# Two transformer layers on eight cores: query weights folded beside x, denominators ahead of values, context products later, leaf parts on GpSimd, other dummies

## Chip, cores and metric

The kernel runs on the 8 cores of one Trainium2 chip. Each core works on one batch element and shares nothing with the others. The metric is the device time in microseconds of the slowest core, from launch to end. A profile shows one execution. Its span runs from the first to the last instruction of a core; some 2 us of the measured time lie around it.

Engines: TensorE (PE; its weight loads are PEld), VectorE (DVE), ScalarE (ACT), GpSimd (POOL) and SyncE (SP), which only issues transfers. TensorE runs at one of two levels, 1.2 or 2.4 GHz. "Dummies" are products of zeros that nobody reads; they keep TensorE working in waits.

## What is computed

Per core x is 128 tokens by 128 features, and the context 120 rows by 128. Every matrix is fp32.

```python
x = x + L0_xattn(values=ctx, keys=ctx, queries=layernorm(x))   # 16 heads of 8; Wq, Wk, Wv are 8x8, shared by all heads
x = x + L0_ffn(layernorm(x))      # 16 routed experts, top 4 of a softmax gate, gelu, and 2 shared experts
x = x + L1_xattn(layernorm(x), ctx, mask)   # one head of 128, masked keys
x = x + L1_ffn(layernorm(x))
# L0_xattn:  softmax(q k^T / sqrt(128)) v, heads joined, @ Wo.T + bo
# L0_ffn:    sum over top-4 experts of gate * down(gelu(up(x))) + shared experts
# L1_xattn:  softmax(where(mask, Q K^T / sqrt(128), -1e9)) V @ Wo + bo
# L1_ffn:    three hard routing trees q, k, v (15 nodes, 16 leaves, hidden 64, ReLU),
#            then softmax(q k^T / sqrt(128)) v over the tokens
```

The output is the last x.

## The kernel before, in words

Every engine has its own program, written out by hand in order; semaphores tie them together (`wait_ge` ahead of an instruction, `then_inc` behind it). An engine runs its instructions strictly in that order, so whatever stands behind a waiting instruction waits too. Nothing is looped over tiles; one 128x128 token block goes through all four stages. The eight PSUM banks carry other names in each stage.

**Start.** ACT's queue issues the transfers of packx (x transposed, and the bias bo) and of x; SP's queue issues the head weights and packk (context transposed and a 4-column pattern), waits for packx, and then issues all the rest one after another (L211 to L223): packb, packc, down0, mask, maskT, up0, leafb, half, w1, w2. TensorE runs six dummies 512 columns wide, then FOLD (L610), which makes Wq Wk^T repeated over the heads; DVE cuts that to its diagonal blocks (`bd`, L402) with a pattern that GpSimd builds. XC0 (L615) centres x; XQ (L619) makes the queries in the keys' space; RB0 (L563, `spread`) spreads rstd of x over the partitions. Narrow dummies of 128 columns stand between them. DVE takes the statistics of x (L404 to L408), and GpSimd takes rstd by a power (L257).

**Attention 0.** `scores` (L568) makes four groups of four heads; DVE takes row maxima (negmax, L414). `scoresT` (L575) makes the transposed scores, `less_max(j)` (L582) takes the maxima off, ACT takes the exponential of each group (probT, L316). `denominators(j)` and `values(j)` (both L590, four products of 32 columns each) sum over the keys. DVE takes the reciprocal (L422) and the normalized output onT (L425). L665 and L666 multiply onT by Wv-Wo products that were made beforehand (CVO_P, L640 and L652) and add them to x in X1 and, transposed, XT1; the parts with x itself are there already (L659 to L661).

**Experts.** ACT squares X1 (L328), GpSimd takes rstd1 (`rstd_of(1)`, L233), TensorE spreads it (RB1). LOG (L673) is the router; `moe_up(RAW)` (L684) runs two chunks on unnormalized x ahead of rstd, the others on x1nT (L394). DVE picks the top four and forms the gate (L430 to L447), which is transposed (L701). L707 is the shared expert, L712 the routed ones, eight chunks.

**Context products for attention 1** don't depend on the tokens: keys and values of the context (L647), Wq centred (L649, and ACT's copy aqc, L330), and from those L669, L670, L674, L675 and L703, with ACT's copies between them. They stand in TensorE's order among attention 0 and the experts.

**Layer 2** (attention 1): x2 (L473), its statistics, rstd2, scores S1 (L725), the transposed masked scores (L731, L735), the exponential p1T (L363), the mixing products (L738 to L740). ACT takes the masks from maskT (L324, L325), GpSimd from mask (L282, L283).

**Leaf network and last attention**: w1 products (L746), w2 products (L774), scores L800, output L808 and DVE's out_sb (L551). The bias table of the leaves is split into three bf16 parts (lpart, lres); DVE makes them (L466, L468, L489), ACT one (L356).

## Time and profile before

| | |
|---|---|
| time, median of 3 runs (lowest to highest) | 50.21 us (49.98 to 50.41) |
| the profiled execution's own time | 50.58 us |
| its span, slowest core (core 4) | 48.6 us |
| spans of cores 0 to 7 | 44.9, 46.7, 44.6, 48.1, 48.6, 46.2, 48.2, 47.8 us |
| busy on core 4: PE, DVE, ACT, POOL | 87%, 48%, 39%, 30% |
| chain that ended last, by engine | PE 80%, DVE 5%, ACT 4%, issue 3%, POOL 1% |
| the same by line, the largest | L746 12%, L774 11%, L558 (dummies) 11% |
| transfers | 5.47 MB, mean 113 GB/s |

The chain is followed back from the last instruction: at each step to what released it, or to the instruction ahead of it on its engine. In a list of it each line has its start, its length and what ran, "x8" being the number of instructions; an fp32 product counts as two. Busy shares are averages over stages with different limits; what a stage is worth is read from the chain there. Times in lists are us from the span's start.

### The profile page before, as it was taken

The numbers are of one execution on the slowest core, as the hardware profiler recorded it, in microseconds if no ns is written. First come the engines' busy times: TensorE is split into PE (matmuls) and PEld (weight loads), VectorE is DVE, ScalarE is ACT, GpSimd is POOL, SyncE is SP. The second block draws the span as 40 slices with busy tenths as digits, with TensorE's granted clock in tenths as the row PEclk, the third lists the DMA queues.
The fourth block names the chain that finished last, engine by engine and source line by source line (L and its number), as shares of the span: only waits on it lengthen the run. The fifth ranks groups of instructions, "written<-read, shape, count | busy, mean of one in ns | idle before, by whom it ended". The sixth has DMA issues, their size and how long they took to land.

```text
span 48.6 us, 984 instructions; the slowest of 8 cores (44.6 to 48.6 us)
## 1 busy us (share of the span) xinstructions
PE 42.5 (87%) x362; PEld 32.4 (67%) x362; DVE 23.4 (48%) x67; ACT 18.9 (39%) x56; POOL 14.4 (30%) x40
## 2 busy tenths in 40 slices
PE   1999899999899999697999989999999999996300
PEld 1318666688667748686996434688899999993100
DVE  0001902395020282268998655554989695821200
ACT  0640250004469911346999423000080999025000
POOL 3870089800000000659000190034009099100000
PEclk9999999999999999999999999999999999999999
DMA  0447997399999989870000000000000000000010
GB/s 0 71 61 179 250 251 218 81 342 290 328 354 303 354 307 395 293 283 40 10 13 0 0 0 7 0 0 0 0 7 0 0 0 0 0 0 0 13 52 2
DMA packets 2028, 5.47 MB, mean 113 GB/s; under 512 B 607, under 2 KB 1383, under 8 KB 1767
## 3 DMA queue, kind: packets, MB, share of 16 engines
q1 hardware_dynamic: 1735, 5.28, 35.9%
q10 hardware_dynamic: 288, 0.13, 1.0%
q8 instruction: 3, 0.05, 0.4%
q14 instruction: 2, 0.02, 0.1%
HBM read 5.34 MB, written 0.07 MB: 111 GB/s over the span
## 4 chain that ended last, share of the span: by engine, by line
PE 80%; DVE 5%; ACT 4%; issue 3%; POOL 1%; DVEq 0%
PE bank L746 12%; PE bank L774 11%; PE bank L558 11%; PE bank L590 5%; PE bank L684 5%; PE bank L568 4%; PE bank L712 4%; PE bank L575 4%; PE bank L582 3%; PE bank L563 2%; PE bank L619 2%; PE bank L610 1%; PE bank L647 1%; ACT probT L316 1%; POOL rstd L233 1%
## 5 line engine op out<-in xcount | busy, mean ns | idle before, releaser
L558 PE MATMUL bank<-zero 128*128 128x128 f16 (+1 forms) x40 | 9.4, 350 | 1.0 <-DVE zero L396 1.0
L233 POOL TENSOR_TENSOR rstd<-ve,minushalf 128x1 f32<-128x1 f32 x3 | 1.7, 571 | 18.0 <-ACT square L328 10.1
L558 PEld LDWEIGHTS bank<-zero 128*128 128x128 f16 x40 | 4.1, 121 | 2.8 <-issue 1.5
L301 POOL TENSOR_TENSOR hid<-biased,taken 128x512 f32<-128x512 f32 x3 | 3.9, 1299 | 4.3 <-ACT biased L373 4.3
L373 ACT ACTIVATE biased<-bank,pc 128x128 f32<-128x128 f32 x8 | 2.3, 367 | 6.2 <-PE bank L746 6.2
L316 ACT ACTIVATE probT<-bank 120x512 f32<-120x512 f32 x4 | 2.3, 597 | 5.4 <-PE bank L582 5.4
L746 PE MATMUL bank<-x3nT,w_sb 128*128 128x128 f32 x32 | 4.2, 280 | 0.0
L746 PEld LDWEIGHTS bank<-x3nT,w_sb 128*128 128x128 f32 x32 | 3.8, 192 | 0.1
L774 PE MATMUL bank<-hid,w_sb 128*128 128x128 f32 x32 | 3.8, 277 | 0.0
L774 PEld LDWEIGHTS bank<-hid,w_sb 128*128 128x128 f32 x32 | 3.7, 192 | 0.0
L414 DVE TENSOR_REDUCE negmax<-bank 128x4 bf16<-128x480 f32 x4 | 2.4, 650 | 1.5 <-PE bank L568 1.5
L575 PEld LDWEIGHTS bank<-xqn,ctxpad 32*120 32x120 f32 x32 | 2.0, 319 | 0.9 <-issue 0.5
L398 DVE TENSOR_TENSOR ctxpad<-pk 128x480 f32<-128x480 f32 x1 | 0.7, 659 | 3.7 <-DMA pk<-in_packk 3.7
L373 ACT ACTIVATE biased<-scaled,pc 128x128 f32<-128x128 f32 x8 | 2.4, 405 | 0.0
L774 PE MATMUL bank<-w_sb,hid 128*128 128x128 f32 x16 | 2.3, 276 | 0.0
L684 PE MATMUL bank<-x1nT,up_sb 128*128 128x128 f32 x14 | 2.0, 282 | 0.3 <-DVE x1nT L394 0.3
L533 DVE SCALAR_TENSOR_TENSOR hid<-biased,taken 128x512 f32<-128x512 f32 x2 | 2.2, 1092 | 0.1
L746 PE MATMUL bank<-x3cT,w_sb 128*128 128x128 f32 x16 | 2.2, 281 | 0.0
L746 PEld LDWEIGHTS bank<-x3cT,w_sb 128*128 128x128 f32 x16 | 2.0, 195 | 0.2 <-issue 0.2
L684 PEld LDWEIGHTS bank<-x1nT,up_sb 128*128 128x128 f32 x14 | 1.7, 191 | 0.5 <-DVE x1nT L394 0.5
L774 PEld LDWEIGHTS bank<-w_sb,hid 128*128 128x128 f32 x16 | 2.0, 191 | 0.0
L568 PE MATMUL bank<-ctxpad,xq 32*128 32x480 f32 x8 | 2.0, 1083 | 0.0
(206 smaller groups left out, 86.0 us busy)
## 6 DMA issues: line engine op xcount, KB each, us to landing
w_sb<-in_w SPq DMA_DIRECT2D x2, 1536.0 KB, 14.5
down_sb<-in_down SPq DMA_DIRECT2D x1, 576.0 KB, 6.7
up_sb<-in_up SPq DMA_DIRECT2D x1, 576.0 KB, 8.0
pc<-in_packc SPq DMA_DIRECT2D x1, 301.5 KB, 4.3
pb<-in_packb SPq DMA_DIRECT2D x1, 193.0 KB, 3.7
leafb_sb<-in_leafb SPq DMA_DIRECT2D x1, 192.0 KB, 7.9
half_sb<-in_half SPq DMA_DIRECT2D x1, 96.0 KB, 8.8
px<-in_packx ACTq DMA_DIRECT2D x1, 64.5 KB, 1.8
```

The lines of the kernel that those rows point to most:

```text
L301: pool.tensor_tensor(hid[:, 4 * g:4 * g + 4, :], biased[:, 4 * g:4 * g + 4, :], taken_of(g), ALU.mult).then_inc(s_hp, 1)
L316: act.activation(probT[:, j, :], SCT[j][0:S2, :], ACT.Exp, scale=SCALE).then_inc(s_p, 1)
L373: last = act.activation(biased[:, k, :], src, ACT.Relu, bias=pc[:, C_B1 + k:C_B1 + k + 1])
L414: dve.tensor_reduce(negmax[:, j, :], SC[j][:, 0:PER * S2].rearrange("t (p k) -> t p k", k=S2), AX.X, ALU.max, negate=True).then_inc(s_nm, 1)
L533: dve.scalar_tensor_tensor(hid[:, 4 * g:4 * g + 4, :], biased[:, 4 * g:4 * g + 4, :], 0.0, taken_of(g), ALU.max, ALU.mult).then_inc(s_hv, 1)
L558: pe.matmul(where[:, 0:cols], zero[:, :].broadcast_to([128, 128]), zero[:, :].broadcast_to([128, cols]), start=True, stop=True, skip_group ...
L568: pe.matmul(SC[j][:, 0:PER * S2], xq[32 * j:32 * j + 32, :], ctxpad[32 * j:32 * j + 32, :, :].rearrange("d p k -> d (p k)"), start=True, s ...
L575: pe.matmul(SCT[j][0:S2, p * T:(p + 1) * T], ctxpad[32 * j:32 * j + 32, p, :], xqn[32 * j:32 * j + 32, :], start=(p == 0), stop=False, til ...
L590: last = pe.matmul(dst[32 * p:32 * p + 32, 0:T], pad[:, at:at + 32], probT[:, j, p * T:(p + 1) * T], start=(j == 0), stop=(j == GROUPS - 1 ...
L684: last = pe.matmul(UP[i][:, (c - c0) * T:(c - c0 + 1) * T], up0_sb[:, c * 128:(c + 1) * 128], src[:, :], start=True, stop=True)
L746: last = pe.matmul(fup(g)[:, i * T:(i + 1) * T], w1_sb[:, c * 128:(c + 1) * 128], src[:, :], start=True, stop=True)
L774: return pe.matmul(FACC[net][:, 0:128], *((w, act) if net < 2 else (act, w)), start=start, stop=stop)
```

## The change

All on the same eight-core program; the lines are those of each kernel.

- **Start.** The head weights have no transfer of their own: Wq and Wk, repeated over 128 rows, ride as 16 further columns of packx. DVE spreads Wq over the heads (`wqrow`), and FOLD contracts over 128 rows instead of 8, so the block pattern holds 1/16. x is issued by SP behind packk; SP's wait covers packk as well as packx; leafb and up0 are issued ahead of down0 and the masks. Wide dummies at the start: 4 for 6; narrow ones: 8, 8 and 3 for 2, 3 and 4.
- **Zero fills** of the two pads, of minusid, ones and a column of vom go from GpSimd to DVE, ahead of everything else there; ctxpad goes behind DVE's statistics.
- **Attention 0.** All denominators stand ahead of all values; X1's parts with x move up; Wq's centring goes behind the values, into a bank of its own; the context's keys and values go behind L665 and L666.
- **Experts.** L669 and L670 move behind RB1; L674, L675 and L703 move behind the last expert product. On DVE x1nT goes ahead of match_replace; the gate is formed from a 0/1 choice and linv - 0.5 (half of what it was, as is the sum that it is divided by), and that sum moves behind x1s.
- **Leaf parts.** Six GpSimd steps take the place of three on DVE and one on ACT. They and the mask steps stand ahead of rstd_of(1).
- **Layer 2.** Wide dummies 3 for 9.

```diff
-            sp.dma_start(heads[:, :], headw).then_inc(s_wh, 16)
             sp.dma_start(pk[:, :], packk).then_inc(s_pk, 16)
+            sp.dma_start(x_sb[:, :], x).then_inc(s_x, 16)
             sp.wait_ge(s_px, 16)
+            sp.wait_ge(s_pk, 16)
             sp.dma_start(pb[:, :], packb).then_inc(s_pb, 16)
             sp.dma_start(pc[:, :], packc).then_inc(s_pc, 16)
+            sp.dma_start(leafb_sb[:, :, :], leafb).then_inc(s_leafb, 16)
+            sp.dma_start(up0_sb[:, :], up0).then_inc(s_up0, 16)
...
             sp.dma_start(down0_sb[:, :, :], down0).then_inc(s_down0, 16)
             sp.dma_start(mask_sb[:, :], mask.broadcast_to([128, S2])).then_inc(s_mask, 16)
             sp.dma_start(maskT_sb[:, :], maskT).then_inc(s_maskT, 16)
-            sp.dma_start(up0_sb[:, :], up0).then_inc(s_up0, 16)
-            sp.dma_start(leafb_sb[:, :, :], leafb).then_inc(s_leafb, 16)
...
-            pool.memset(minusid[:, :], 0.0).then_inc(s_mi0, 1)
-            pool.wait_ge(s_mi0, 1)
+            pool.wait_ge(s_leafb, 16)
+            pool.tensor_copy(lpart[0][:, :, :], leafb_sb[:, :, :]).then_inc(s_leaf, 1)
+            pool.wait_ge(s_leaf, 1)
+            pool.tensor_scalar(lres0[:, :, :], lpart[0][:, :, :], pb[:, B_P0:B_P0 + 1], None, ALU.mult).then_inc(s_leaf, 1)
+            pool.wait_ge(s_leaf, 2)
+            pool.tensor_tensor(lres[:, :, :], lres0[:, :, :], leafb_sb[:, :, :], ALU.add).then_inc(s_leaf, 1)
+            pool.wait_ge(s_leaf, 3)
+            pool.tensor_copy(lpart[1][:, :, :], lres[:, :, :]).then_inc(s_leaf, 1)
+            pool.wait_ge(s_leaf, 4)
+            pool.tensor_scalar(lres0[:, :, :], lpart[1][:, :, :], pb[:, B_P1:B_P1 + 1], None, ALU.mult).then_inc(s_leaf, 1)
+            pool.wait_ge(s_leaf, 5)
+            pool.tensor_tensor(lpart[2][:, :, :], lres0[:, :, :], lres[:, :, :], ALU.add).then_inc(s_leaf, 1)
             pool.wait_ge(s_mask, 16)
             pool.tensor_scalar(mscale[:, :], mask_sb[:, :], SCALE, None, ALU.mult).then_inc(s_mk, 1)
             pool.tensor_scalar(mneg[:, :], mask_sb[:, :], -NEG, NEG, ALU.mult, ALU.add).then_inc(s_mk, 1)
+            rstd_of(1)
+            pool.wait_ge(s_linv, 1)
+            pool.tensor_scalar(lexp[:, :], linv[:, :], -0.5, None, ALU.add).then_inc(s_lexp, 1)
...
-            act.dma_start(x_sb[:, :], x).then_inc(s_x, 16)
...
+            act.wait_ge(s_aqp, 1)
+            act.activation(aqc[:, :], CVO_P[:, 256:256 + D], ACT.Copy).then_inc(s_cpr, 1)
             act.wait_ge(s_maskT, 16)
             act.activation(mscaleT[:, :], maskT_sb[:, :], ACT.Copy, scale=SCALE).then_inc(s_mT, 1)
             act.activation(mnegT[:, :], maskT_sb[:, :], ACT.Copy, scale=-NEG, bias=NEG).then_inc(s_mT, 1)
...
+            dve.memset(onepad[:, :], 0.0).then_inc(s_zeros, 1)
+            dve.memset(vpad[:, :], 0.0).then_inc(s_zeros, 1)
+            dve.memset(minusid[:, :], 0.0).then_inc(s_zeros, 1)
+            dve.memset(ones[:, :], 1.0).then_inc(s_mid1, 1)
+            dve.memset(vom[:, DM:DM + 1], 1.0).then_inc(s_mid1, 1)
+            dve.wait_ge(s_px, 16)
+            dve.tensor_copy(wqrow[:, :, :], px[:, None, X_WQ:X_WQ + HD].broadcast_to([128, HEADS, HD])).then_inc(s_wq, 1)
...
+            normalize(1, RB1)
             dve.wait_ge(s_topk, 1)
             dve.match_replace(rest[:, :], top8[:, :], LOG[:, 0:EXPERTS], GONE).then_inc(s_rest, 1)
-            normalize(1, RB1)
...
             pe.wait_ge(s_zero, 1)
-            warm(6)
-            pe.wait_ge(s_wh, 16)
-            pe.matmul(FOLD[:, 0:D], heads[:, 0:D], heads[:, None, D:D + HD].broadcast_to([HD, HEADS, HD]), start=True, stop=True
-                      ).then_inc(s_fold, 1)
-            warm(2, cols=128)
-            pe.wait_ge(s_px, 16)
+            warm(4)
+            pe.wait_ge(s_wq, 1)
+            pe.matmul(FOLD[:, 0:D], wqrow[:, :, :].rearrange("p h e -> p (h e)"),
+                      px[:, None, X_WK:X_WK + HD].broadcast_to([128, HEADS, HD]), start=True, stop=True).then_inc(s_fold, 1)
             pe.wait_ge(s_cen, 2)
             pe.matmul(XC0[:, 0:T], cen[:, 0:D], px[:, X_T:X_T + T], start=True, stop=True).then_inc(s_xc0p, 1)
-            warm(3, cols=128)
+            warm(8, cols=128)
             pe.wait_ge(s_bd, 1)
             pe.wait_ge(s_xc0, 1)
             pe.matmul(XQ[:, 0:T], bd[:, :], xcT0[:, :], start=True, stop=True).then_inc(s_xqp, 1)
-            warm(4, cols=128)
+            warm(8, cols=128)
             pe.wait_ge(s_r0, 1)
             pe.wait_ge(s_id, 1)
             spread(RB0, 0).then_inc(s_rb0, 1)
+            warm(3, cols=128)
...
             less_max(0)
-            warm(4, DEN, 128)
+            warm(5, DEN, 128)
             less_max(1)
-            warm(2, DEN, 128)
-            pe.wait_ge(s_op, 2)
+            warm(3, DEN, 128)
             denominators(0)
-            pe.wait_ge(s_vp, 2)
-            values(0)
-            less_max(2)
-            pe.wait_ge(s_pb, 16)
-            pe.matmul(CVO_P[:, 0:D], pb[:, B_WO:B_WO + 128], pb[:, B_WV:B_WV + 128], start=True, stop=True).then_inc(s_cvop, 1)
-            denominators(1)
-            less_max(3)
-            warm(2, cols=128)
-            values(1)
-            pe.wait_ge(s_pc, 16)
-            for i, w in ((0, C_AK), (1, C_AV)):
-                pe.matmul(CTXP[:, i * 128:i * 128 + S2], pc[:, w:w + 128], pk[:, CX_T:CX_T + S2], start=True, stop=True
-                          ).then_inc(s_cp, 1)
-            pe.matmul(CTXP[:, 256:256 + D], pc[:, C_AQ:C_AQ + 128], cen[:, 0:D], start=True, stop=True).then_inc(s_cp, 1)
-            denominators(2)
-            pe.wait_ge(s_cvoT, 1)
-            pe.matmul(CVO_P[:, 128:128 + DM], cvoT[:, :], cen[:, :], start=True, stop=True).then_inc(s_cvop, 1)
-            values(2)
-            denominators(3)
-            values(3)
-            warm(2, WARM0)
             pe.wait_ge(s_xb, 1)
             pe.wait_ge(s_tiny, 3)
             pe.matmul(X1[:, 0:1], epsrow[:, 0:T], epsrow[:, T:T + 1], start=True, stop=True, skip_group_check=True)
             pe.matmul(X1[:, 1:DM + 1], xb[:, :], cen[:, :], start=False, stop=False, skip_group_check=True)
+            less_max(2)
+            pe.wait_ge(s_pb, 16)
+            pe.matmul(CVO_P[:, 0:D], pb[:, B_WO:B_WO + 128], pb[:, B_WV:B_WV + 128], start=True, stop=True).then_inc(s_cvop, 1)
+            less_max(3)
+            denominators(1)
+            denominators(2)
+            pe.wait_ge(s_cvoT, 1)
+            pe.matmul(CVO_P[:, 128:128 + DM], cvoT[:, :], cen[:, :], start=True, stop=True).then_inc(s_cvop, 1)
             pe.matmul(XT1[:, 0:T], cen[:, 0:D], xb[:, :], start=True, stop=False, skip_group_check=True)
-            warm(4, WARM0, 128)
+            denominators(3)
+            pe.wait_ge(s_vp, 1)
+            for j in range(GROUPS):
+                values(j)
+            pe.wait_ge(s_cvoc, 1)
+            pe.wait_ge(s_pc, 16)
+            pe.matmul(CVO_P[:, 256:256 + D], pc[:, C_AQ:C_AQ + 128], cen[:, 0:D], start=True, stop=True).then_inc(s_aqp, 1)
+            warm(3, WARM0, 128)
             pe.wait_ge(s_onT, 1)
...
             pe.matmul(X1[:, 1:DM + 1], onT[:, :], cvoc[:, :], start=False, stop=True, skip_group_check=True).then_inc(s_y0, 1)
             pe.matmul(XT1[:, 0:T], cvoc[:, 0:D], onT[:, :], start=False, stop=True, skip_group_check=True).then_inc(s_x1T, 1)
-            pe.wait_ge(s_cpr, 3)
-            pe.matmul(CTXP[:, P_K:P_K + S2], aqc[:, :], kT1[:, :], start=True, stop=True).then_inc(s_cp, 1)
-            pe.matmul(CTXP[:, P_B:P_B + S2], pc[:, C_BQ:C_BQ + 1].broadcast_to([128, 128]), kT1[:, :], start=True, stop=True
-                      ).then_inc(s_cp, 1)
+            for i, w in ((0, C_AK), (1, C_AV)):
+                pe.matmul(CTXP[:, i * 128:i * 128 + S2], pc[:, w:w + 128], pk[:, CX_T:CX_T + S2], start=True, stop=True
+                          ).then_inc(s_cp, 1)
             pe.wait_ge(s_xcT, 1)
             pe.matmul(LOG[:, 0:EXPERTS], xcT[1][:, :], pc[:, C_RT:C_RT + EXPERTS], start=True, stop=True).then_inc(s_lg, 1)
-            pe.matmul(CTXP[0:S2, P_C:P_C + 1], kT1[:, :], pc[:, C_BQ:C_BQ + 1], start=True, stop=True).then_inc(s_cp, 1)
-            pe.matmul(CTXP[:, P_V:P_V + S2], pc[:, C_AO:C_AO + 128], vT1[:, :], start=True, stop=True).then_inc(s_cp, 1)
...
-            warm(2, WARM1, 128)
+            pe.wait_ge(s_cpr, 3)
+            pe.matmul(CTXP[:, 0:S2], aqc[:, :], kT1[:, :], start=True, stop=True).then_inc(s_cp, 1)
+            pe.matmul(CTXP[:, 128:128 + S2], pc[:, C_BQ:C_BQ + 1].broadcast_to([128, 128]), kT1[:, :], start=True, stop=True
+                      ).then_inc(s_cp, 1)
             pe.wait_ge(s_xn, 1)
...
-            pe.wait_ge(s_vom, 1)
+            pe.wait_ge(s_cpr, 5)
+            pe.matmul(CTXP[0:S2, P_C:P_C + 1], kT1[:, :], pc[:, C_BQ:C_BQ + 1], start=True, stop=True).then_inc(s_cp, 1)
+            pe.matmul(CTXP[:, P_V:P_V + S2], pc[:, C_AO:C_AO + 128], vT1[:, :], start=True, stop=True).then_inc(s_cp, 1)
             pe.wait_ge(s_x1s, 1)
-            warm(2)
             pe.wait_ge(s_xc, 1)
             pe.transpose(XT2[:, 0:T], x2[:, :], ident[:, :]).then_inc(s_xcTp, 1)
-            warm(2)
+            warm(1, WARM2)
             pe.wait_ge(s_xcT, 2)
             pe.wait_ge(s_mk, 3)
             pe.matmul(S1[:, 0:S2], x2T[:, :], aKm[:, :], start=True, stop=True).then_inc(s_as, 1)
             pe.matmul(XC2[:, 0:T], cen[:, 0:D], x2T[:, :], start=True, stop=True).then_inc(s_xc2p, 1)
             pe.wait_ge(s_r, 2)
             spread(RB2, 2).then_inc(s_rb, 1)
-            warm(1)
+            pe.wait_ge(s_ccol, 1)
+            pe.wait_ge(s_cpr, 6)
+            pe.matmul(CTXP[0:S2, P_M:P_M + DM], voT[:, :], cen[:, :], start=True, stop=True).then_inc(s_vomp, 1)
             pe.wait_ge(s_xn, 2)
             pe.matmul(S1T[0:S2, 0:T], aKm[:, :], xnT[2][:, :], start=True, stop=False)
-            warm(1)
             pe.wait_ge(s_ax, 1)
-            pe.wait_ge(s_mid, 3)
+            pe.wait_ge(s_mid, 1)
             pe.matmul(S1T[0:S2, 0:T], s1max[:, 0:1].broadcast_to([T, S2]), minusid[:, :], start=False, stop=True).then_inc(s_asT, 1)
-            warm(2)
+            warm(1, WARM2)
+            pe.wait_ge(s_vom, 1)
+            pe.wait_ge(s_mid1, 2)
             pe.wait_ge(s_ae, 1)
```

On TensorE, at the start of the program (L566 in the new kernel, L558 in the old, is the dummy; `px,cen` is XC0, `xcT,bd` XQ, `ident,rstd` RB0, `ctxpad,xq` the scores). Before:

```order
L558 MATMUL bank<-zero 128x512 x6
L610 MATMUL bank<-heads 128x128
L558 MATMUL bank<-zero 128x128 x2
L615 MATMUL bank<-px,cen 128x128
L558 MATMUL bank<-zero 128x128 x3
L619 MATMUL bank<-xcT,bd 128x128
L558 MATMUL bank<-zero 128x128 x4
L563 MATMUL bank<-ident,rstd 128x128
L568 MATMUL bank<-ctxpad,xq 128x480 x4
```

And now:

```order
L566 MATMUL bank<-zero 128x512 x4
L620 MATMUL bank<-px,wqrow 128x128
L623 MATMUL bank<-px,cen 128x128
L566 MATMUL bank<-zero 128x128 x8
L627 MATMUL bank<-xcT,bd 128x128
L566 MATMUL bank<-zero 128x128 x8
L571 MATMUL bank<-ident,rstd 128x128
L566 MATMUL bank<-zero 128x128 x3
L576 MATMUL bank<-ctxpad,xq 128x480 x4
```

Two wide dummies left the front, FOLD and XC0 stand next to each other, and ten more narrow dummies stand ahead of the scores.

On TensorE, the end of attention 0 (`probT,onepad` are denominators, `probT,vpad` values, `cvoc,onT` is the output product). Before, from the key and value products of the context on:

```order
L647 MATMUL bank<-pk,pc 128x120 x2
L649 MATMUL bank<-cen,pc 128x128
L590 MATMUL bank<-probT,onepad 32x128 x4
L652 MATMUL bank<-cen,cvoT 128x129
L590 MATMUL bank<-probT,vpad 32x128 x4
L590 MATMUL bank<-probT,onepad 32x128 x4
L590 MATMUL bank<-probT,vpad 32x128 x4
L558 MATMUL bank<-zero 128x512 x2
L659 MATMUL bank<-epsrow 128x1
L660 MATMUL bank<-cen,xb 128x129
L661 MATMUL bank<-xb,cen 128x128
L558 MATMUL bank<-zero 128x128 x4
```

And now, from the last less_max on:

```order
L590 MATMUL bank<-diag,negmax 120x128 x4
L598 MATMUL bank<-probT,onepad 32x128 x8
L655 MATMUL bank<-cen,cvoT 128x129
L656 MATMUL bank<-xb,cen 128x128
L598 MATMUL bank<-probT,onepad 32x128 x4
L598 MATMUL bank<-probT,vpad 32x128 x16
L663 MATMUL bank<-cen,pc 128x128
L566 MATMUL bank<-zero 128x128 x3
L666 MATMUL bank<-cvoc,onT 128x129
```

The last denominator now stands ahead of all sixteen value products, and the key and value products and the wide dummies are gone from this place.

On TensorE behind the output product, up to the first expert products on normalized x (`x1cT,up_sb` are the two raw chunks, `pc,x1cT` is LOG). Before:

```order
L666 MATMUL bank<-onT,cvoc 128x128
L669 MATMUL bank<-kT,aqc 128x120
L670 MATMUL bank<-kT,pc 128x120
L673 MATMUL bank<-pc,x1cT 128x16
L674 MATMUL bank<-pc,kT 120x1
L675 MATMUL bank<-vT,pc 128x120
L684 MATMUL bank<-x1cT,up_sb 128x128 x2
L563 MATMUL bank<-ident,rstd 128x128
L558 MATMUL bank<-zero 128x128 x2
L684 MATMUL bank<-x1nT,up_sb 128x128 x5
```

And now:

```order
L667 MATMUL bank<-onT,cvoc 128x128
L669 MATMUL bank<-pk,pc 128x120 x2
L672 MATMUL bank<-pc,x1cT 128x16
L680 MATMUL bank<-x1cT,up_sb 128x128 x2
L571 MATMUL bank<-ident,rstd 128x128
L689 MATMUL bank<-kT,aqc 128x120
L690 MATMUL bank<-kT,pc 128x120
L680 MATMUL bank<-x1nT,up_sb 128x128 x5
```

On GpSimd the same stretch holds rstd1 (`rstd<-ve,minushalf`), and now:

```order
L275 AFFINE_SELECT minusid<-minusid 128x128
L279 CAST lpart<-leafb_sb 128x384
L281 TENSOR_SCALAR lres<-lpart,pb 128x384
L283 TENSOR_TENSOR lres<-lres,leafb_sb 128x384
L285 CAST lpart<-lres 128x384
L287 TENSOR_SCALAR lres<-lpart,pb 128x384
L289 TENSOR_TENSOR lpart<-lres 128x384
L291 TENSOR_SCALAR mscale<-mask_sb 128x120
L292 TENSOR_SCALAR mneg<-mask_sb 128x120
L237 TENSOR_TENSOR rstd<-ve,minushalf 128x1
```

The key and value products stand where L669 and L670 stood, those stand behind RB1, L674 and L675 are gone from here, and GpSimd has eight steps ahead of rstd1 that before stood on DVE and ACT or behind it.

## Rows read from the trace of the kernel before

**Rows 1.** Chain that ended last, core 4, start: start us, length us, what.

```profile
0.98 2.74 PE bank L558 x6
...
5.34 0.28 ACT xcT L308
...
6.53 0.43 PE bank L558 x4
6.96 0.39 PE bank L563
7.34 1.92 PE bank L568 x8
...
11.62 0.61 ACT probT L316
```

**Rows 2.** Chain, core 4, its last vector instruction.

```profile
45.47 0.35 DVE out_sb L551
```

**Rows 3.** Chain, core 2, the scores, the first exponential and the end.

```profile
6.17 1.02 PE bank L568 x8
...
8.46 0.60 ACT probT L316
...
42.28 0.35 DVE out_sb L551
```

**Rows 4.** Busy time in stretches, core 6: stretch, PE (count), PEld, DVE, ACT, POOL, granted clock, DMA, GB/s.

```profile
6.00:12.00 6.00, 5.28 (x61) 3.69 (x60) 2.94 (x7) 1.33 (x4) 3.19 (x10) 0.72 0.68 193
```

**Rows 5.** Order of time, core 4, SP's queue: start us, length us, what.

```profile
2.64 0.33 SPq L214 DMA_DIRECT2D pb<-in_packb  x1
3.01 0.43 SPq L215 DMA_DIRECT2D pc<-in_packc  x1
```

**Rows 6.** Groups of instructions, GpSimd, core 4: busy us, mean ns, idle before.

```profile
L301 POOL TENSOR_TENSOR hid<-biased,taken 128x512 f32<-128x512 f32 x3 | 3.9, 1299 | 4.3 <-ACT biased L373 4.3
...
L271 POOL COPY vpad<-pb 120x128 f32<-120x128 f32 x1 | 0.3, 290 | 0.0
```

**Rows 7.** Transfers, core 4: KB each, median us from issue to landing.

```profile
w_sb<-in_w SPq DMA_DIRECT2D x2, 1536.0 KB, 14.5
...
up_sb<-in_up SPq DMA_DIRECT2D x1, 576.0 KB, 8.0
pc<-in_packc SPq DMA_DIRECT2D x1, 301.5 KB, 4.3
...
x_sb<-in_x ACTq DMA_DIRECT2D x1, 64.0 KB, 3.6
```

**Rows 8.** Chain, core 4, the end of attention 0.

```profile
14.83 0.64 PE bank L647 x4
...
16.47 0.79 PE bank L590 x24
17.27 0.54 PE bank L558 x2
...
18.98 0.29 PE bank L665 x2
```

**Rows 9.** Order of time, core 4, three DVE instructions.

```profile
17.11 0.96 DVE L422 RECIPROCAL rden<-bank 128x128 f32<-128x128 f32 x1 [0.31 <-PE bank L590]
...
37.23 0.87 DVE L533 SCALAR_TENSOR_TENSOR hid<-biased,taken 128x512 f32<-128x512 f32 x1
...
39.21 1.31 DVE L533 SCALAR_TENSOR_TENSOR hid<-biased,taken 128x512 f32<-128x512 f32 x1
```

**Rows 10.** Order of time, core 4, two waits of TensorE behind L665, in brackets.

```profile
19.89 0.48 PE L669 MATMUL bank<-kT,aqc 128*128 128x120 f32 x2 [0.40 <-ACT aqc L330]
...
22.26 1.38 PE L684 MATMUL bank<-x1nT,up_sb 128*128 128x128 f32 x10 [0.34 <-DVE x1nT L394]
```

**Rows 11.** Chain, core 4, two context products among the experts.

```profile
20.73 0.20 PE bank L674 x2
20.93 0.32 PE bank L675 x2
```

120 lines of the change are left out of this document (54 added, 66 removed).

## The prediction, made before the changed kernel ran

> **What bounds the kernel now.** I read the spans of the cores first, then the chain of work that ended last on the slowest core (core 4) and on the fastest (core 2), then the order of time around the places where the two part. The reader should see that one stretch makes the whole difference. From the first exponential (probT) to the last vector instruction the chain takes 45.47 - 11.62 = 33.85 us on core 4 [rows 1, 2] and 42.28 - 8.46 = 33.82 us on core 2 [rows 3]. The span is set by how late probT starts, and the slowest core sets the time.
>
> Up to probT the cores differ by TensorE's rate. The same eight score products (L568) take 1.92 us on core 4 [rows 1] and 1.02 us on core 2 [rows 3]: core 4 is at the lower level (1.2 GHz) there, core 2 at the upper (2.4). The granted clock is printed as 1.00 in core 4's stretch, so the rate is read from durations. Before it both had run the same six wide dummies, 2.74 us of them on core 4 [rows 1]; what core 4 lacked came later, or not in time. On core 6 the clock was lost in between: 0.72 on average from 6 to 12 us [rows 4], which at half rate is (1 - 0.72)/0.5 x 6 = 3.4 us. So the start has three parts: the dummies, the products between them, and waits in which TensorE does little.
>
> Behind probT the chain is nearly all TensorE: work in its queue is paid in full, unless it stands in a wait.
>
> **Start, up to probT (term 1).** The query weights now ride with x, in one pack. In the old kernel that pack had landed by 2.64, when SP passes its wait [rows 5]. The changed kernel adds one DVE copy of 128x128 (a copy of about that shape took 0.29 on GpSimd [rows 6]), so FOLD starts near 3.0 where it started at 0.98 + 2.74 = 3.72 [rows 1]: -0.7. Ten more narrow dummies (19 for 9) cost 0.43/4 = 0.11 each at the lower rate [rows 1], +1.1; they fill the wait for xcT, 0.28 [rows 1]: -0.3. At the lower rate scores would then start at 7.34 - 0.7 + 1.1 - 0.3 = 7.4, as now. What counts is the rate. TensorE's queue is now filled from 3.0 to the scores, against core 4's sparser 3.7 to 7.3, and I take it that each core is at the upper level when its scores start, not after. From there core 2's rows give 8.46 - 6.17 = 2.3 to probT [rows 3], so 7.4 + 2.3 = 9.7 on the slowest core instead of 11.62: **-1.9**. Bounds: the rate comes up as early as on core 2 and the dummies take half (8.6, -3.0); or as late as on core 4 (no gain). x itself, issued near 1.2 as before, landed 3.6 behind its issue [rows 7]; in the old chain RB0 (L563) already follows a dummy, not x's statistics [rows 1], and it comes no earlier at the lower rate, so x stays hidden. The DVE memsets taken from GpSimd stand ahead of the pack's landing; if they ran past it, FOLD would be late by as much.
>
> **probT to the attention output, L665 (term 2).** It is 18.98 - 11.62 = 7.36 us now [rows 1, 8]. Out of this stretch go the two context products (0.64), two wide dummies (0.54) [rows 8] and three narrow ones net (0.17 at half of 0.11): -1.35. All denominators now stand ahead of the values, so the reciprocal (0.96 [rows 9]) runs beside the sixteen value products. 24 instructions of this kind take 0.79 [rows 8], so their 32 take 1.05, and with the query product and the dummies behind them TensorE has about 1.45 us to do, while DVE needs 0.96 and then a normalization like its other 128x128 steps: about even, up to 0.3 not covered. X1's two products move ahead of less_max(2) and delay the third exponential, but values(0) and the waits behind it leave the same place, so the fourth starts where it does now. **-1.2** (from -1.0 to -1.4).
>
> **L665 to the routed experts' last product (term 3).** Now TensorE idles 0.40 ahead of L669, for the aqc copy, and 0.34 ahead of the main up products [rows 10]. The change puts the context products (0.64, from term 2) into the first wait and L669 and L670 into the second; L674 and L675 (0.20, 0.32 [rows 11]) go behind the last expert product, and a narrow pair (0.11 at the upper rate) goes. Sum: +0.64 - 0.20 - 0.32 - 0.40 - 0.34 - 0.11 = -0.73. The values' centring (L703) leaves as well, a pair of products like L675: -0.3. The gate follows LOG, which is earlier by as much, and x1nT no longer stands behind match_replace. **-1.0** (-0.7 to -1.1).
>
> **From the experts to layer 2's end (term 4).** L674 and L675 (0.52) now stand behind the last expert product, beside the addition that makes x2: about even. ACT's voT stands ahead of x2T: +0.1. One wide dummy (0.54/2 = 0.27 [rows 8]) leaves ahead of L735: -0.2. **-0.1** (to +0.1).
>
> **GpSimd and the masks (term 5).** Six leaf steps and two mask steps now stand in GpSimd's queue ahead of rstd1, and ACT's maskT copies, as before, ahead of the square. Both stand behind transfers. SP now waits for pk too; with x's 3.6 from an issue at 0.8 that is 4.4, 1.8 later than 2.64 [rows 5, 7]. pc landed at 3.01 + 4.3 = 7.3 [rows 5, 7], so now 9.1, and leafb behind it near 9.8. For a leaf step of 384 columns the bounds are 0.29 (128 columns, copy) and 1.30 (512, two inputs) [rows 6]; I take 0.87, nearer the second by size: 9.8 + 5.2 + 0.9 for the mask steps = 15.9. The masks follow up0, which landed 8.0 behind an issue near 4.9 [rows 7]; 176 KB more and 1.8 us give about 15.3. rstd1 is needed 0.9 behind L665 (where ACT has passed the square: L669 waits for the copy after it [rows 10]), at 9.7 + 7.36 - 1.2 + 0.9 = 16.8. **0**, with 0.9 us of cover; at 1.30 a step it is 18.5, or +1.7. DVE loses its leaf steps, off the path.
>
> One rule bears on this. The Trainium skill (SBUF — State Buffer, section Who interferes with whom) has DVE and GpSimd share a port pair, held by one instruction at a time, in conflict when the DVE instruction reads two SBUF inputs. The trace agrees: the same DVE step took 0.87 once and 1.31 us beside GpSimd's products [rows 9]. By the rule leaf steps would be held up where such DVE work runs; between 9.8 and 15.9 DVE's inputs lie in PSUM for the most part, so by it the sum stays.
>
> **Sum.** -1.9 - 1.2 - 1.0 - 0.1 = -4.2 from the profiled execution's 50.58 us gives 46.4. That execution lies 0.37 above the median of the runs (50.21), so the median goes to **46.0**.
>
> **Rivals.**
> - *The clock falls in layer 2.* Wide dummies between the last expert product and the leaf network drop from nine to three. For it: core 6 lost the upper level [rows 4]. Against it: TensorE has real products all through there, and gains three. Price: 3.4 us at half rate, half of which is lost, 1.7: 47.7. The Trainium skill (TensorE: Matmul & The Clock Gate, Part 1) says that half rate is the default and activity releases it; core 6 agrees, and this rival is that rule's.
> - *The leaf steps hold rstd1*, as bounded in term 5: 46.0 + 1.7 = 47.7 at most, 46.9 halfway. For it: no row has these shapes on GpSimd. Against it: 0.9 of cover.
> - *The start doesn't do what it says*: with four wide dummies for six and narrow ones that count too little, the slowest core still comes up after its scores. Term 1 is 0: 50.21 - 2.3 = 47.9. For it: six wide dummies were not enough on core 4. Against it: core 4 was sparser behind them.
> - *The masks land late* (the other side). maskT stands behind 1.8 MB, and ACT waits for it ahead of the square, needed near 16.3. It decides from 16.3 + 4.2 = 20.5 us. With the 14.5 us that the large weights take [rows 7] from an issue near 6.6 it lands at 21.1, and the time is 50.21 + 0.6 = 50.8, slower by over 1%. Against it: up0, from nearly the same place, landed at 12.9.
>
> **How the numbers follow.** Forecast 0.55 (45.0 to 47.0), clock falls 0.13, leaf steps late 0.12, start unchanged 0.12, masks late 0.08. The range runs from 45.0 (term 1 near its better bound) to 48.3 (past the unchanged start); outside are the masks and the tails of the others, 0.2 in all. One per cent is about what a measurement of this kernel can tell from no change. All cases but the last are faster by more: 0.92. Masks up to the point of decision fall within 1%: 0.04, and beyond it: 0.04.
>
> **What would show it.** Term 1: score products near 1.0 us on all cores, probT by 9.7 on the slowest. Term 2: 6.2 us from probT to the product that stands at L665 now. Term 3: the main up products 2.5 behind that. Term 5: rstd1 waiting for the square, not for leaf steps or masks. I am wrong if the score products still take near 2 us on some core, if the leaf network's products run at half rate, or if ACT waits for maskT.

## The result, and the profile after

The changed kernel takes 46.66 us (median; 45.96 to 47.3), the kernel before 50.31 us on the same chip: a ratio of 0.920 (0.907 to 0.932). The forecast was 46.0 us, within 45.0 to 48.3. Medians take in all executions, ratios leave out those with a disturbed die or over 1.5% above the kernel's fastest, so the two differ at times; where too few were left, the single executions are given. Gains below go by the ratios, a hundredth of which is 0.50 us.

The chain of work that ended last, slowest core (core 1): start us, length us, what.

```profile
0.80 2.38 DMA px<-in_packx
...
3.19 0.54 DVE wqrow L413
...
3.78 0.80 PE bank L620 x2
...
7.77 1.92 PE bank L576 x8
9.69 1.01 PE bank L583 x32
...
16.71 0.49 PE bank L666 x2
17.20 0.22 PE bank L667 x2
17.42 0.44 PE bank L669 x4
...
19.29 1.38 PE bank L680 x10
...
21.45 1.91 PE bank L709 x16
...
23.50 0.36 DVE x L485
...
27.33 0.46 PE bank L739 x2
...
28.91 1.09 PE bank L747 x8
...
42.42 0.35 DVE out_sb L559
```

L620 is FOLD, L576 the scores, L583 the transposed scores, L666 the attention output (L665 before), L669 the context products, L680 the main up products, L709 the experts' last products, L747 layer 2's w1 products. The first exponential starts at 11.10 on this core:

```profile
11.10 1.11 ACT L327 ACTIVATE probT<-bank 120x512 f32<-120x512 f32 x2 [4.11 <-PE bank L590]
```

Laid beside core 4 of before, this chain parts by stage:

| stretch | before | after | change | forecast |
|---|---|---|---|---|
| start to probT | 11.62 [rows 1] | 11.10 | -0.52 | -1.9 |
| probT to the output product | 7.36 [rows 1, 8] | 5.61 | -1.75 | -1.2 |
| output product to the experts' end and layer 2's end | 26.49 [rows 2, 8] | 25.71 | -0.78 | -1.0 and -0.1 |
| last vector instruction | 45.47 [rows 2] | 42.42 | -3.05 | -4.2 |

The profiled execution fell by more, 50.58 to 46.5 us. Another 0.8 us lies in the output transfer: 2.4 us to landing on core 4 before, 1.6 on every core after. The last 0.2 lies outside the profiled work. The forecast's sum, -4.2, came out near the measured -4.08 with the help of 0.8 us that it does not contain, and that is luck. By the medians the time fell by 3.65 us.

Core 4 was the slowest before by this transfer. The latest probT of that execution was core 3's, 11.90 us, so the start's -0.52 would be -0.80 from there.

The scores still take 1.92 us here, the lower level. The order of time of TensorE on core 1 and then on core 2, which had the wait ahead of FOLD shorter:

```profile
0.98 1.89 PE L566 MATMUL bank<-zero 128*128 128x512 f16 x4 [0.98 <-DVE zero L406]
3.78 0.80 PE L620 MATMUL bank<-px,wqrow 128*128 128x128 f32 x2 [0.91 <-DVE wqrow L413]
...
7.70 1.99 PE L576 MATMUL bank<-ctxpad,xq 32*128 32x480 f32 x8
```

```profile
3.40 0.80 PE L620 MATMUL bank<-px,wqrow 128*128 128x128 f32 x2 [0.52 <-DVE wqrow L413]
...
7.22 1.09 PE L576 MATMUL bank<-ctxpad,xq 32*128 32x480 f32 x8
```

Four wide dummies end at 2.87, and FOLD waits for the copy wqrow: 0.52 us on cores 0, 2, 4, 5 and 6, 0.90 on 1, 3 and 7. Scores take 1.09 on cores 0 and 2, 1.23 and 1.40 on 6 and 5, and 1.73 to 1.99 on 1, 3, 4 and 7. So the wait is the suspect, and the experiments begin there; core 4, at the lower level behind a wait of 0.53 us, already says that its length is not all.

GpSimd on core 1 in order of time (the first and last leaf step, the mask steps, the norm):

```profile
8.74 0.50 POOL L279 CAST lpart<-leafb_sb 128x384 bf16<-128x384 f32 x1 [1.15 <-DMA leafb_sb<-in_leafb]
...
13.66 1.00 POOL L289 TENSOR_TENSOR lpart<-lres 128x384 bf16<-128x384 f32 x1
14.76 0.51 POOL L291 TENSOR_SCALAR mscale<-mask_sb 128x120 f32<-128x120 uint8 x1
15.35 0.29 POOL L292 TENSOR_SCALAR mneg<-mask_sb 128x120 f32<-128x120 uint8 x1
17.68 0.58 POOL L237 TENSOR_TENSOR rstd<-ve,minushalf 128x1 f32<-128x1 f32 x1 [2.04 <-ACT square L338]
```

The norm waits for ScalarE's square, 2.04 us behind GpSimd's last step: the leaf steps cost nothing here. On core 6, whose scores come earlier, 0.41 us of this is left:

```profile
16.41 0.58 POOL L237 TENSOR_TENSOR rstd<-ve,minushalf 128x1 f32<-128x1 f32 x1 [0.41 <-ACT square L338]
```

### The profile page after: what moved, and what is told of

Its sections match the earlier page's. It is cut to its first block, busy times and chain, and to the rows that moved or that the text cites. A ratio compares the mean times of both kernels' runs of the same rounds, so it can differ in the third digit from the quotient of the medians.

```text
span 44.8 us, 983 instructions; the slowest of 8 cores (43.0 to 44.8 us)
## 1 busy us (share of the span) xinstructions
PE 38.9 (87%) x359; PEld 31.7 (71%) x359; DVE 23.5 (52%) x70; ACT 18.5 (41%) x55; POOL 19.1 (43%) x42
## 4 chain that ended last, share of the span: by engine, by line
PE 77%; DVE 6%; DMA 5%; issue 2%; ACT 2%; POOL 1%; DVEq 0%
PE bank L747 13%; PE bank L775 12%; PE bank L566 6%; DMA px<-in_packx 5%; PE bank L680 5%; PE bank L598 5%; PE bank L576 4%; PE bank L709 4%; PE bank L590 2%; PE bank L583 2%; PE bank L620 2%; PE bank L571 1%; POOL rstd L237 1%; DVE wqrow L413 1%; PE bank L627 1%
## 5 line engine op out<-in xcount | busy, mean ns | idle before, releaser
L566 PE MATMUL bank<-zero 128*128 128x128 f16 (+1 forms) x37 | 6.8, 325 | 1.0 <-DVE zero L406 1.0
L566 PEld LDWEIGHTS bank<-zero 128*128 128x128 f16 x37 | 3.9, 131 | 1.7 <-DVE zero L406 1.0
L747 PE MATMUL bank<-x3nT,w_sb 128*128 128x128 f32 x32 | 4.2, 280 | 0.0
L747 PEld LDWEIGHTS bank<-x3nT,w_sb 128*128 128x128 f32 x32 | 3.8, 192 | 0.1
L747 PE MATMUL bank<-x3cT,w_sb 128*128 128x128 f32 x16 | 2.2, 281 | 0.0
L747 PEld LDWEIGHTS bank<-x3cT,w_sb 128*128 128x128 f32 x16 | 2.0, 194 | 0.2 <-issue 0.2
L709 PE MATMUL bank<-down_sb,gated 128*128 128x128 f32 x16 | 2.1, 281 | 0.0
L583 PEld LDWEIGHTS bank<-xqn,ctxpad 32*120 32x120 f32 x32 | 1.4, 223 | 0.9 <-issue 0.9
L576 PE MATMUL bank<-ctxpad,xq 32*128 32x480 f32 x8 | 2.0, 1083 | 0.0
L680 PE MATMUL bank<-x1nT,up_sb 128*128 128x128 f32 x14 | 1.9, 282 | 0.0
L709 PEld LDWEIGHTS bank<-down_sb,gated 128*128 128x128 f32 x16 | 1.9, 191 | 0.0
```

What stands on the lines that cost most here:

```text
L566: pe.matmul(where[:, 0:cols], zero[:, :].broadcast_to([128, 128]), zero[:, :].broadcast_to([128, cols]), start=True, stop=True, skip_group ...
L576: pe.matmul(SC[j][:, 0:PER * S2], xq[32 * j:32 * j + 32, :], ctxpad[32 * j:32 * j + 32, :, :].rearrange("d p k -> d (p k)"), start=True, s ...
L583: pe.matmul(SCT[j][0:S2, p * T:(p + 1) * T], ctxpad[32 * j:32 * j + 32, p, :], xqn[32 * j:32 * j + 32, :], start=(p == 0), stop=False, til ...
L680: last = pe.matmul(UP[i][:, (c - c0) * T:(c - c0 + 1) * T], up0_sb[:, c * 128:(c + 1) * 128], src[:, :], start=True, stop=True)
L709: last = pe.matmul(Y1[:, 0:D], gated[:, c, :], down0_sb[:, c, :], start=(i == 0 and c == c0), stop=(c == GATED - 1), skip_group_check=True)
L747: last = pe.matmul(fup(g)[:, i * T:(i + 1) * T], w1_sb[:, c * 128:(c + 1) * 128], src[:, :], start=True, stop=True)
```

## The experiments

**The start.** Seven kernels vary what TensorE does from the wide dummies to the scores, or what it waits for there. The first undoes the whole start, but for the zero fills and the order of the later transfers, which stay as changed.

```diff
-FOLD on the pack (x, weights), wqrow on VectorE; dummies 4 wide, then 8, 8, 3 narrow
+FOLD on the heads' own transfer (8 rows); 6 wide, then 2, 3, 4, 0 narrow
```

> The changed kernel with the whole start as before: head weights in a transfer of their own, FOLD over 8 rows, x on ScalarE's queue, six wide dummies and 2, 3 and 4 narrow ones. All else as changed. What the start is worth, measured by undoing it. If the chains of the two profiles tell it right (probT on the slowest core 11.6 to 11.9 before, 11.1 now), it is worth 0.5 to 0.8 us and this kernel takes 47.2 to 47.5 us; if term 1 of the prediction holds (1.9), it takes 48.5. probT on the slowest core back near 11.7 by both.

46.86 us, ratio 0.927 (0.921 to 0.934). The start of the change, as it stands, is worth 0.4 us (0.927 - 0.920), and the intervals overlap; all else of the change is worth 3.6 (1 - 0.927). Both theories missed: the time lies under 47.2, and probT starts at 11.18 on the latest core, not near 11.7. So with nearly the old start it still comes 0.72 earlier than on core 3 before; whether that is an edit that stays or chance, with one traced execution of each kernel, is not shown.

```diff
-            warm(4)
+            warm(6)
...
-            warm(8, cols=128)   # behind XC0, behind XQ
+            warm(3, cols=128)   # and 4; 2 behind FOLD, none behind RB0
```

> The changed kernel with only the dummies of the start as before: six wide ones, then 2, 3, 4 and 0 narrow ones. Two theories of why five of eight cores still run their scores at the lower level. Gap theory: what they lack is work between the last wide dummy (2.87 us) and FOLD (3.40 to 3.78); the two further wide dummies fill it, and this kernel is at 45.5 to 46.3 us. Density theory: what decides is how full the stretch from FOLD to the scores is; this one is sparse again, scores near 1.9 us on several cores, probT on the slowest at 11.3 or later, 46.9 to 47.5 us.

46.42 us, ratio 0.926 (0.921 to 0.930). FOLD now follows the sixth dummy, and six cores have their scores at 1.09; on cores 5 and 7 they take 1.98. The time lies between the two theories: the wait is closed, and the sparse middle of before leaves two cores behind.

```diff
-            warm(4)
+            warm(6)
```

> The changed kernel with six wide dummies at the front instead of four; the narrow ones stay at 8, 8, 3. They end near 3.72, where FOLD starts on three cores anyway (3.78), and 0.3 late on the other five. Gap theory: all or nearly all cores have the upper level when the scores start, score products 1.0 to 1.2 us, probT on the slowest core by 10.0 instead of 11.1, 45.4 to 45.9 us. Rival, narrow work counts too little whatever stands ahead: scores still near 1.9 us on some core, probT 11.1 to 11.4, 46.6 to 46.9 us.

45.20 us (45.02 to 45.59), ratio 0.904 (0.898 to 0.911): the intervals overlap a little, but every execution is shorter than every one of the changed kernel. The chain, core 4:

```profile
6.77 1.02 PE bank L576 x8
...
14.67 0.49 PE bank L666 x2
...
17.41 1.38 PE bank L680 x10
...
40.53 0.35 DVE out_sb L559
```

All eight cores have their scores at 1.02 in the chain (1.09 in the order of time), and probT starts between 8.94 and 9.62 where it started between 9.33 and 11.10. Two wide dummies more, in a wait, make the kernel 0.8 us faster.

The earlier start uses up GpSimd's cover. On core 4 the norm follows the mask steps without a wait for the square:

```profile
16.00 0.58 POOL L237 TENSOR_TENSOR rstd<-ve,minushalf 128x1 f32<-128x1 f32 x1
```

There and on core 0 the main up products start 2.74 and 2.75 us behind the output product, on core 7 2.63, on the other five 2.59, so the leaf steps cost up to 0.16 us on cores that are not the slowest.

```diff
             act.dma_start(px[:, :], packx).then_inc(s_px, 16)
+            act.dma_start(pk[:, :], packk).then_inc(s_pk, 16)
+            act.dma_start(x_sb[:, :], x).then_inc(s_x, 16)
...
-            sp.dma_start(pk[:, :], packk).then_inc(s_pk, 16)
-            sp.dma_start(x_sb[:, :], x).then_inc(s_x, 16)
```

> The changed kernel with packk and x issued by ScalarE's queue behind the pack of x, so that the pack has the transfer engines to itself at first. Its landing took 2.25 to 2.43 us in the changed kernel against 1.8 to 2.1 before, where only the small head weights were issued beside it. If that is the other transfers' doing, it lands in 1.8 to 2.0, FOLD starts at 3.0 on all cores, and the time falls by 0.3 to 0.8 us (45.9 to 46.4). If it is its 16 further columns, the landing stays at 2.3 and the time at 46.5 to 46.9.

48.48 us, ratio 0.963 (0.954 to 0.971). The first half came as expected: the pack lands in 1.8 to 2.0 us where it took up to 2.4 beside another transfer, FOLD starts at 2.95 to 3.06, and with a wait of at most 0.18 us all cores have their scores at 1.09 or 1.10. But the chain of core 1 goes elsewhere:

```profile
1.21 3.37 DMA pk<-in_packk
...
5.54 5.70 DMA leafb_sb<-in_leafb
...
11.30 0.51 POOL lpart L277
...
17.32 0.51 POOL mscale L289
...
18.20 0.56 POOL rstd L235
```

SyncE waits for packk before it issues the rest, so leafb lands at 11.24, and GpSimd's steps end only at 18.20: the rival that they hold the norm is here.

```diff
             sp.wait_ge(s_px, 16)
-            sp.wait_ge(s_pk, 16)
```

> The kernel of e4_pack_alone (four wide dummies, packk and x behind the pack on ScalarE's queue, 48.48 us) with one wait less: SyncE waits for the pack alone before it issues pb, pc and the rest, not for packk too. Theory (what e4 lost is the GpSimd leaf chain that starts when leafb has landed, 11.24 us there against 8.6 us in the changed kernel, and that then holds the first norm): pb, pc and leafb are issued 2 us earlier, leafb lands by about 9.3 us, GpSimd is done with the leaf steps and the masks before the first norm, which waits for its square again; 44.6 to 45.6 us, with all score products still near 1.0 us. Rival (e4 lost by transfers that run into each other, and pb now runs into packk and x): packk or x lands at 5 us or later, the scores start at 7.3 us or later on some core, and the time is 46.5 us or more.

46.92 us (46.27 to 47.06), ratio 0.933 (0.920 to 0.946). On seven of eight cores what was expected came: spans of 42.9 to 43.6 us, and core 0's chain runs from the output product into TensorE's queue, with no leaf step in it. Seven cores have their scores at 1.09 behind waits of up to 0.30 us ahead of FOLD, core 1 at 1.20. So half of what e4 lost against e3 came back. The signs of the rival came as well (packk took up to 3.8 us, and core 7's scores start at 7.61), but core 7 still ends at 43.6. The eighth core, at 45.1, shows the last rival of the prediction. ScalarE in order of time, core 6:

```profile
17.23 0.20 ACT L333 ACTIVATE mscaleT<-maskT_sb 120x1 f32<-120x1 uint8 x1 [1.96 <-DMA maskT_sb<-in_maskT]
```

There maskT took 11.5 us to land, against 7.7 to 9.1 on the other cores, and the square stands behind it. Whether the masks also made the other executions slow is not shown.

```diff
-            warm(4)
+            warm(5)
...
-            dve.tensor_copy(wqrow[:, :, :], px[...])
+            act.activation(wqrow[:, :, :], px[...], ACT.Copy)
```

> The changed kernel with five wide dummies for four and the broadcast copy wqrow on ScalarE in place of VectorE; transfers as in the changed kernel. Five wide dummies end at 0.98 + 5 x 0.457 = 3.27 us. Theory (any wait of TensorE ahead of FOLD leaves it at the lower level; the copy on VectorE took 0.28 us or, beside GpSimd's constants, 0.54 us): the copy ends near 3.4 us on ScalarE, which shares nothing with GpSimd, so FOLD starts 0.3 us earlier than with six dummies (3.73 us) with a gap of at most 0.2 us, all score products near 1.0 us: 44.9 to 45.2 us. Rival (a gap of 0.1 to 0.2 us already leaves some cores at the lower level, or ScalarE's copy takes 0.5 us or more): some core's score products near 1.9 us, 46.0 to 46.6 us.

Four executions: 45.18, 46.02, 46.58 and 46.69 us; too scattered for a ratio. FOLD starts at 3.37 to 3.56, up to 0.4 us ahead of e3, with a wait of at most 0.26, and all scores take 1.09 to 1.11. The best execution is as forecast; in the profiled one (46.02) core 1 waited 1.65 us for maskT, as in e9.

```diff
-FOLD on the pack, 4 wide dummies
+FOLD on the heads' own transfer (8 rows); 6 wide, then 2, 8, 8, 3 narrow
```

> The changed kernel with the head weights loaded and folded apart from x as before (FOLD waits for its own small transfer, x on ScalarE's queue), six wide dummies as before, but the narrow dummies of the change (8, 8 and 3). It parts the two halves of the change's start, with e1_start_old (46.86 us) and the kernel with six wide dummies (45.20 us) beside it. Theory (all that the start has to give is the denser dummies over a gap that is closed; folding the weights with x gives nothing itself): score products near 1.0 us on all cores, 45.0 to 45.5 us. Rival (the pack with the weights starts FOLD's successors sooner, so both halves are needed): 46.0 to 46.9 us, as e1.

46.62 us, ratio 0.933 (0.924 to 0.942): the theory fell, the rival holds. Core 0, TensorE in order of time:

```profile
3.66 0.79 PE L619 MATMUL bank<-heads 8*128 8x128 f32 x2
4.38 0.40 PE L565 MATMUL bank<-zero 128*128 128x128 f16 x2
4.57 0.74 PE L624 MATMUL bank<-px,cen 128*128 128x128 f32 x2
...
8.02 1.97 PE L575 MATMUL bank<-ctxpad,xq 32*128 32x480 f32 x8
```

There is no wait between the dummies and the scores, from 0.98 to 8.02 us, and still these run at the lower level; only core 7 has them at 1.09, the others take 1.19 to 1.98. So the denser dummies give nothing with the old FOLD (e1 against e11), the new FOLD little with the old dummies (e1 against e2), and both together, with the wait closed, 1.1 us (e1 against e3). The folded FOLD works on 128 rows where the old one had 8; that this is what holds the others back was not tried apart. What e3, e4 and e10 show is that with the new FOLD and the denser dummies, closing the wait brings all eight cores up, whether by two more dummies, by an earlier pack, or by one more dummy and the copy on ScalarE.

**The order, on the six-dummy kernel (e3, 0.904),** whose cores start alike, so that half a microsecond can be read.

```diff
             denominators(0)
+            values(0)
...             (the same for groups 1 to 3)
-            for j in range(GROUPS):
-                values(j)
```

> The kernel with six wide dummies (all eight cores start their scores at the upper level, 45.20 us) with one more edit: the value products stand behind each group's denominators again, as before the change. Theory (term 2 of the prediction: the order alone shortened the stretch from the first probT to the attention output product): that stretch, 5.6 us with the new order, goes back to 6.3 to 7.3 us and the kernel to 45.9 to 46.9 us. Rival (the old 7.36 us came from products at the lower clock, the order gives nothing): the stretch stays at 5.6 to 5.8 us and the kernel at 45.2 us.

45.76 us, ratio 0.912 (0.907 to 0.916), +0.4 us; the intervals overlap, and the chains decide. On core 4 probT starts at 9.04 and the output product at 15.27, 6.23 us later where e3 has 9.06 and 14.67, 5.61. What comes back is the reciprocal (0.97 us, on the chain) and the step behind it, here on core 0, where the same stretch is 9.53 to 15.76:

```profile
14.35 0.97 DVE rden L439
...
15.41 0.30 DVE onT L442
...
15.76 0.49 PE bank L668 x2
```

```diff
             denominators(1)
+            for i, w in ((0, C_AK), (1, C_AV)):
+                pe.matmul(CTXP[:, i * 128:i * 128 + S2], ...)
             denominators(2)
```

> The kernel with six wide dummies (45.20 us) with one more edit: the four context products, 0.44 us in all, stand ahead of the denominators of group 2 again, ahead of the attention output product, as before. Theory (term 3: behind the output product they lie in a stretch in which TensorE would wait for the first norm anyway): the output product comes 0.4 us later, the main up products as much later, the kernel at 45.5 to 45.7 us. Rival (they are on the path in either place): the output product 0.4 us later, the up products at the same time as now, 45.2 us.

45.73 us, ratio 0.915 (0.910 to 0.919), +0.5 us; the intervals touch. Chain of core 0:

```profile
11.83 0.64 PE bank L655 x4
...
15.29 0.49 PE bank L670 x2
...
17.89 1.38 PE bank L681 x10
```

The products take 0.64 here (0.44 behind the output product), and the output product comes 0.73 later behind probT than in e3. Then 2.59 or 2.60 us pass to the main up products on every core, where five cores of e3, with the products in this stretch, have 2.59: behind the output product the work was free.

**The rivals that did not come in the changed kernel.**

```diff
-            pool.tensor_copy(lpart[0], leafb_sb) ... (six leaf steps on GpSimd)
+            dve.tensor_copy(lpart[0], leafb_sb) ... (three on VectorE, one on ScalarE)
```

> The kernel with six wide dummies (45.20 us) with one more edit: the leaf parts are made on VectorE and ScalarE again, as before, and GpSimd is rid of its six leaf steps. Theory (term 5: GpSimd's steps end some 2 us before the first norm needs GpSimd, so they cost nothing where they are, and on VectorE they lay under other work as well): 45.1 to 45.3 us. Rival (on VectorE and ScalarE they stood in the way of the work between the denominators and the output product, so that a part of the gain of terms 2 and 3 is the leaf parts' move): 45.5 to 45.9 us. Second rival (GpSimd's steps slow VectorE by the time they share): 44.7 to 45.0 us.

Ratio 0.896 (0.889 to 0.902; six executions from 44.68 to 46.95 us). It overlaps e3's interval, so where the leaf parts are made is worth nothing that can be told here. The chains tell a little more: all cores have the main up products 2.59 us behind the output product, so what e3 loses there on two cores is gone, but on core 0 VectorE's leaf steps now stand on the chain ahead of x, and the last vector instruction comes 0.1 us later behind the main up products on every core (23.22 to 23.24 us, in e3 23.12 or 23.13). The slowest core's last vector instruction starts at 40.94, in e3 at 40.95.

```diff
-            warm(1, WARM2)      (three places in layer 2)
-            warm(1, WARM2)
-            warm(1)
```

> The kernel with six wide dummies (45.20 us) with the three wide dummies of layer 2 left out, the ones that stood ahead of waits there before the change too. Theory of the rival that the clock falls in layer 2 where the early waits are filled less: without them the w1 products of the second layer go at the lower level, 8 of them in 1.9 us and more instead of 1.09, and the kernel at 46.5 to 47.0 us. Other theory (they keep nothing up here, the waits there are short): w1 products stay at 1.09 us for 8, and the kernel at 44.9 to 45.2 us.

47.21 us, ratio 0.939 (0.933 to 0.945): the clock falls. Core 2, busy time by stretch (PE, PEld, DVE, ACT, POOL, granted clock, DMA share, GB/s), and the chain:

```profile
20.00:24.00 4.00, 3.16 (x24) 2.56 (x23) 2.14 (x10) 2.33 (x7) 1.32 (x3) 1.00 0.49 188
24.00:28.00 4.00, 3.43 (x14) 2.49 (x14) 1.78 (x8) 0.37 (x2) 0.20 (x1) 0.61 0.00 2
28.00:33.00 5.00, 5.00 (x29) 4.77 (x29) 1.84 (x6) 0.46 (x2) 0.81 (x2) 0.63 0.00 0
```

```profile
25.18 0.77 PE bank L737 x2
...
27.48 2.01 PE bank L744 x8
...
32.77 1.09 PE bank L744 x8
```

Eight w1 products take 2.01 us at the lower level and 1.09 later at the upper. In six of seven executions one to four cores have a mean clock of 0.92 to 0.95 over the span. The three wide dummies that the change left in layer 2 keep off 1.7 us by the ratios (0.939 - 0.904), 2.0 by the medians.

```diff
             sp.dma_start(pc[:, :], packc).then_inc(s_pc, 16)
+            sp.dma_start(mask_sb[:, :], ...)
+            sp.dma_start(maskT_sb[:, :], maskT)
             sp.dma_start(leafb_sb[:, :, :], leafb).then_inc(s_leafb, 16)
```

> The kernel with six wide dummies (45.20 us, executions 45.02 to 45.59) with the two mask transfers issued right behind pc, ahead of leafb, up0 and down0, where they stood behind these three. It looks at the rival that the masks are late: in the profiles of e9 and e10 maskT landed 11.5 and 11.2 us after its issue on one core, in place of some 8.4 us, and held the mask row, the square behind it in ScalarE's queue, and so the first norm of that core. Theory (the time left to the masks is used up in some executions, and an earlier issue gives it back): maskT is issued near 4.4 us in place of 5.8 us and lands by 12.8 us, no core waits for it, no execution lies above 45.6 us, median 44.9 to 45.2 us. Rival (the masks land when the queue has drained, whatever their place; or leafb and the expert weights behind them now come late): maskT lands at 14 us still, or the first norm waits for the leaf steps, and the median is 45.3 us or more.

48.72 us (47.9 to 50.91), far above e3; no ratio. The masks came early, and the theory fell by what stood behind them. Core 6:

```profile
4.93 6.42 DMA leafb_sb<-in_leafb
...
16.35 0.99 POOL lpart L289
...
18.31 0.56 POOL rstd L237
...
19.68 2.50 PE bank L680 x10
```

leafb, issued 1.0 us later than on core 6 of the changed kernel, lands over 2 us later (11.35, against 7.8 to 9.2 on the cores of the changed kernel), and the leaf steps hold the norm, as in e4. TensorE waits 2.15 us for it, and then the clock is 0.61 from 20 to 24 us: ten main up products take 2.50 us for 1.38. Five of eight cores have a mean clock of 0.96 in this execution; on the other three it stays at 1.00.

## Why the prediction was right in the time and wrong in the start

**Term 1, the start, failed.** By the prediction's own sign, score products near 2 us on some core, it was wrong here: they take 1.73 to 1.99 on four. The step was "I take it that each core is at the upper level when its scores start": -1.9 us, and -0.52 came on the chain (0.4 by e1). It had FOLD at 3.0 behind a copy of 0.29; the pack, with packk now beside it, landed 2.2 to 2.4 us after its issue, the copy took 0.54 on core 1, and TensorE stood idle up to 0.91 us between dummies and FOLD. That the queue "is now filled from 3.0 to the scores" was so from 3.4 to 3.8 on, but the hole ahead of that, from 2.87, was in no term. With the hole filled (e3) probT starts at 9.62 at the latest, where 9.7 was said, and the start gives 1.1 us against e1. In the start, the rival that it does nothing was nearer to the changed kernel than the forecast. The Trainium skill (TensorE: Matmul & The Clock Gate, Part 1) has half rate as the default, released by activity at a point that differs from run to run. The trace agrees in that the point differs between cores, with scores from 1.09 to 1.98 us on cores with the same wait of 0.52 or 0.53 us; but on core 0 of e11 TensorE works without a wait from 0.98 us and is still at half rate when its scores start at 8.02, so activity alone does not tell when it comes.

**Term 2, to the output product, was under-sized.** -1.75 instead of -1.2. In this stretch the order itself gives 0.62 (e5) and the context products 0.73 (e6); the rest, 0.4, is put down to the dummies, which no run here tried apart. The old stretch took 7.36 or 7.37 us on all eight cores, whatever the level of their scores, so none of it hung on the start. The sum had left the order's own gain out, and up to 0.3 of the reciprocal open; it is covered whole.

**Term 3 was over-sized by 0.2 and term 4 by 0.1.** From the output product to the end of the experts' last products it is 23.36 - 16.71 = 6.65 us, with the main up products 2.58 behind the output product (2.5 forecast). The context products in the wait are borne out by e6. Terms 2 to 4 together gave -2.53, where -2.3 was forecast.

**Term 5 held in the changed kernel, and by luck.** A leaf step takes 0.91 on average on core 1 (0.87 taken), 1.0 with the gap behind it. SyncE's wait for packk cost little, since packk landed with the pack: leafb was there at 8.6 on core 1, not 9.8. So GpSimd ended at 15.64, against 15.9 in the sum. The norm was needed at 17.68, against 16.8, because the start was late: that makes most of the 2.04 us of cover where 0.9 was forecast. Core 6 had 0.41, and with the start as forecast (e3) the leaf steps hold the norm on cores 0 and 4. e4 and e12 show how fast the rest goes.

**The rivals.** The clock in layer 2 did not fall in the changed kernel, and e8 shows that the three dummies left there keep it up (1.7 us, the price forecast). The leaf steps hold the norm in e4 and e12. The masks were in time in the changed kernel's profile, and late by up to 1.96 us on one core in e9 and e10; they stand much nearer to the path than a chance of 0.08 at 20.5 us had it, though no run was slower than before for it.

## What to carry to other kernels

With the new start all eight cores came up in the profiles that left at most 0.26 us between the wide dummies and FOLD (e3, e4 and e10; the changed kernel left 0.52 to 0.91): compare where the last dummy ends with where the first real product starts, on every core, and try dummies until the two meet (here two more gave 0.8 us). A closed wait is not enough by itself (e2, e11), so read the durations behind it as well. Before moving a transfer, list what lands behind it and what engine queue that holds; 1.0 us of issue became 3.5 us of time (e12 against e3). When one stage gets earlier, look again at the steps that had time to spare beside it. When a sum agrees with the result, still check it stage by stage, since here 0.8 us of the profiled gain was an output transfer.
